# Batch loops of two attention stages written out as straight code in a decoder layer

## The edit

Each `Fori` over batches, two in SyncE's programs and two in each of the other four engines', becomes a Python loop. The body is then emitted once for each batch, and `b` is a number: waits are on constants, and there is no register and no jump. All ten places have the same edit:

```diff
 # self_attention, sync
-            with sp.Fori(1, B) as b:
+            for b in range(1, B):
                 sp.wait_ge(proj_done, at(b, N_PROJ, 0))
                 load_xT(bass.ds(b, 1))
...
 # self_attention, tensor (the same for vector, gpsimd and scalar)
-            with pe.Fori(0, B - 1) as b:
+            for b in range(0, B - 1):
                 batch(b, True)
             batch(B - 1, False)
...
 # cross_attention_and_experts, sync
-            with sp.Fori(1, B) as b:
+            for b in range(1, B):
                 sp.wait_ge(v_done, at(b, K_TILES, 0))
...
 # cross_attention_and_experts, tensor (the same for vector, gpsimd and scalar)
-            with pe.Fori(0, B - 1) as b:
+            for b in range(0, B - 1):
                 batch(b)
             last_batch(B - 1)
```

More of the change, by code:

```diff
@@ L494, in _ @@
                 job(0, j)
-            with dve.Fori(0, B - 1) as b:
+            for b in range(0, B - 1):
                 batch(b, True)
@@ L555, in _ @@
                 rope_sines(0, i)
-            with pool.Fori(0, B - 1) as b:
+            for b in range(0, B - 1):
                 batch(b, True)
@@ L635, in _ @@
                 copy_turned(0, i)
-            with act.Fori(0, B - 1) as b:
+            for b in range(0, B - 1):
                 batch(b, True)
```

## The computation

```python
x = _layernorm(x + attn(x))           # 32 heads of 64, 8 KV heads, rope, causal window of 128, sinks
x = _layernorm(x + xattn(x, ctx, lens))  # 16 heads of 16; ctx is (4, 1601, 256)
x = _layernorm(x + ffn(x))            # 64 experts, top 8, plus a shared expert

# inside xattn, for each batch b:
q = rms_norm(x @ w_q.T + b_q, g_q)
k, v = rms_norm(ctx_txt @ w_k.T + b_k, g_k), ctx_txt @ w_v.T + b_v
k_img, v_img = rms_norm(ctx_img @ w_k_img.T + b_k_img, g_k_img), ctx_img @ w_v_img.T + b_v_img
out = (attention(q, k_img, v_img) + attention(q, k, v, kv_mask)) @ w_o.T + b_o
```

## Baseline

| what | value |
|---|---|
| median of 3 runs | 1285.24 us (1285.01 to 1287.51) |
| profiled execution, its own time | 1284.31 us |
| its span in the profile | 1282.5 us |
| mean granted TensorE clock | 0.979 |
| TensorE matmuls busy | 1168.6 us, 91% of the span |
| VectorE busy | 920.2 us, 72% |
| ScalarE busy | 644.5 us, 50% |
| GpSimd busy | 445.3 us, 35% |
| queue q8, instructions | 59 packets, 0.97 MB |
| queue q14, instructions | 49 packets, 0.40 MB |
| instructions in the span | 24491 |

### Profiler output for the unedited kernel

One profiled execution on the slowest core, in us unless ns is written; L12 is line 12 of the kernel. 1 busy time (PEld: TensorE's weight loads), 2 busy tenths in 40 slices (PEclk: granted clock), 3 DMA queues, 4 the chain that ended last, 5 costly groups with the idle time before them and its releaser, 6 DMA issues.

```text
span 1282.5 us, 24491 instructions
## 1 busy us (share of the span) xinstructions
PE 1168.6 (91%) x7948; PEld 746.2 (58%) x7948; DVE 920.2 (72%) x1820; ACT 644.5 (50%) x1541; POOL 445.3 (35%) x586
## 2 busy tenths in 40 slices
PE   6999989999877899897998979988999999999997
PEld 3555555555466544574446634566444788888885
DVE  5866867758738778586877777687786777777776
ACT  1632723714605556692667746685676333333331
POOL 4655655546616400350004400053000343344333
PEclk9999999999988999998999989999899999999999
DMA  8000000000000100001000010000101333333311
GB/s 338 10 9 1 16 0 0 16 0 18 30 1 1 52 2 2 2 2 54 1 2 2 1 54 2 1 2 1 41 1 61 121 116 110 102 112 114 115 60 44
DMA packets 24376, 51.86 MB, mean 40 GB/s; under 512 B 4168, under 2 KB 8202, under 8 KB 24140
## 3 DMA queue, kind: packets, MB, share of 16 engines
q1 hardware_dynamic: 21788, 40.72, 9.9%
q10 hardware_dynamic: 2480, 9.77, 2.0%
HBM read 49.16 MB, written 1.32 MB: 39 GB/s over the span
## 4 chain that ended last, share of the span: by engine, by line
PE 52%; issue 8%; DVE 6%; ACT 3%; POOL 2%; DVEq 0%; POOLq 0%; ACTq 0%
PE outs L1588 8%; PE xscore L1568 8%; PE wide L846 7%; PE wide L1535 6%; PE wide L872 4%; PE outs L846 3%; PE xturn L846 3%; PE xscore L872 3%; PE wide L1435 3%; PE wide L1466 2%; ACT probs L2167 2%; PE xscore L1435 1%; DVE mx_part L1863 1%; DVE qTx L1888 1%; ACT kTx L2116 1%
## 5 line engine op out<-in xcount | busy, mean ns | idle before, releaser
L2167 ACT ACTIVATE probs<-xscore 128x512 f32<-128x512 f32 (+1 forms) x416 | 225.2, 593 | 118.5 <-PE xscore L1568 116.4
L1863 DVE TENSOR_REDUCE mx_part<-wide 128x1 f32<-128x448 f32 x352 | 197.9, 616 | 22.5 <-PE wide L1535 21.6
L1113 POOL TENSOR_TENSOR act_w<-prod,mix_w 128x512 f32<-128x512 f32 x66 | 107.0, 1622 | 183.8 <-DVE prod L1017 183.8
L1568 PE MATMUL xscore<-qTx,kTx 128*128 128x256 bf16 (+1 forms) x832 | 137.6, 283 | 23.5 <-DVE qTx L1888 13.5
L1588 PE MATMUL outs<-probs,v 128*32 128x256 f32 (+2 forms) x1792 | 143.9, 396 | 0.1
L598 ACT ACTIVATE probs<-score,negm 128x128 f32<-128x128 f32 (+1 forms) x256 | 104.1, 419 | 59.8 <-DVE negm L391 57.5
L1568 PEld LDWEIGHTS xscore<-qTx,kTx 128*128 128x128 bf16 (+1 forms) x832 | 64.1, 100 | 120.0 <-ACT probs L2167 79.1
L542 POOL TENSOR_TENSOR probs<-probs,rden 128x256 f32<-128x256 f32 (+1 forms) x128 | 103.6, 839 | 58.8 <-DVE rden L407 58.8
L513 POOL TENSOR_TENSOR y_sin<-hT,sin 128x256 f32<-128x256 f32 x80 | 91.5, 1163 | 76.5 <-DVE hT L434 76.3
L1535 PE MATMUL wide<-kTx,qT 128*128 128x448 bf16 (+1 forms) x448 | 108.5, 343 | 2.2 <-ACT v L2157 1.9
L846 PE MATMUL wide<-h_parts,w_parts 128*128 128x512 f32 x420 | 103.6, 394 | 0.5 <-DVE gated L1009 0.5
(11 more groups left out here) (199 smaller groups left out, 2328.7 us busy)
## 6 DMA issues: line engine op xcount, KB each, us to landing
mix_w<-mix_rows SPq DMA_DIRECT2D x66, 256.0 KB, 3.3
weights<-in_pairs SPq DMA_DIRECT2D x33, 384.0 KB, 3.1
ctxT<-in_ctxT SPq DMA_DIRECT2D x3, 1601.0 KB, 6.8
shared<-in_qkv_wT ACTq DMA_DIRECT2D x3, 1024.0 KB, 10.0
w_out<-in_out_wT ACTq DMA_DIRECT2D x1, 2048.0 KB, 19.6
ctxT<-in_ctxT ACTq DMA_DIRECT2D x1, 1601.0 KB, 20.5
b_qkv<-in_qkv_b ACTq DMA_DIRECT2D x3, 512.0 KB, 11.0
xT<-in_xT SPq DMA_DIRECT2D x4, 256.0 KB, 2.8
```

Source lines behind the costliest of these rows:

```text
L1113: self.nc.gpsimd.tensor_tensor(self.act_w[:, par, :], self.prod[:, par, :], self.mix[c][:, slot, :], ALU.mult)\
L1568: mm = nc.tensor.matmul(score[pair][0:n, e * T:(e + 1) * T], kT[:, g * GH + j, t * P:t * P + n], qT[:, g % 2, j, :], start=True, stop=True)
L1863: nc.vector.tensor_reduce(mx_part[:, q, e, c - 1:c] if c else mx[:, q, e, 0:1], max_bank(g, i)[:, 0:cols], AX_X, ALU.max).then_inc(mx_read ...
L2167: nc.scalar.activation(probs[0:n, m % 6, :, :].rearrange("p e t -> p (e t)"), score[pair][0:n, :], ACT.Exp).then_inc(exp_done, 1)
```

## Forecast, written ahead of the run

It took TensorE to nearly fill both attention stages, with cross-attention's jumps on the path. From 1285.24 us it took 7.0 us for two jumps and 1.7 us for register waits, giving 1276.5 us; predicted 1276 us, range 1270.5 to 1280 us.

## Timing with the edit

About level: a run takes 0.49% less time than it did.

| | before | changed |
|---|---|---|
| median | 1285.86 us (1285.01 to 1287.94, 5 runs) | 1279.76 us (1278.41 to 1281.30, 5 runs) |
| ratio | | 0.9951, 95% interval 0.9936 to 0.9966 |
| profiled execution, its own time | 1284.31 us | 1279.76 us |
| its span | 1282.5 us | 1277.7 us |
| mean granted TensorE clock | 0.979 | 0.979 |

The kernel is faster by 6.1 us (by the ratio 6.3 us).

The account below looks back on a forecast made before the run.

Parts of the forecast that it names:

- The jump back of the cross-attention loops costs 3.5 us: Ends of cross-attention loop passes: 5.42 us across a jump against 1.94 us at the exit; two jumps removed give 7.0 us.
- one jump: Cross-attention, end of a loop pass: one jump back costs 3.48 us, all on the path.
- Nothing in self-attention: Self-attention loops: TensorE, VectorE and the others ran across the same kind of jump without a gap, so no gain counted.
- Register waits are worth 1.7 us: Group edges of three looped batches: 0.07 us per handoff, about two per group, four groups, 1.7 us as an estimate.
- The joined steps: Where a batch's end meets the next one's keys, through VectorE, ScalarE and GpSimd: perhaps one to three us more.
- It adds only code: Both attention stages: two more copies of each body are added; every matmul, reduction and activation stays as it is.
- The rival, a fetch stall in the longer straight code: Six written-out bodies: one 3.5 us fetch stall in each adds 21 us, giving 1297 us; chance of slower 0.03.

## Review

### Why the prediction was right in direction and a third too large

**The jump back of the cross-attention loops costs 3.5 us: right, and this is the main cause of the measured outcome.** The prediction read 5.42 us from the transposes of the maxima to the first score matmul across a jump, and 1.94 us where the loop falls through, and took the difference twice, 7.0 us. In the changed kernel the distance is 1.85 us. At the second jump it had been 5.62 us, a little more than was counted. Loops cut so that one of two jumps went away lost exactly the piece at the end of that pass (1.97 us from the transposes to the score matmul there) and kept one of 3.68 us at the other; that kernel took 1280.9 us against 1285.5 us on its chip. Writing out both stages took the kernel from 1285.86 us to 1279.76 us. That lies just inside the upper end of the forecast's range, 1280 us; the range was not drawn for the loss that used it up, and that it still held is luck.

**Which engine stands still: the prediction left it at "one jump", and the chain of waits named VectorE alone.** With VectorE's loop alone written out the ratio was 0.9998 (0.9981 to 1.0015) and the distance was still 5.42 us, since TensorE stood still by itself beside it. With TensorE's and VectorE's loops both written out it fell to 1.85 us, ratio 0.9966 (0.9950 to 0.9982). ScalarE's standstill, hidden in time in which it waits for TensorE anyway, then stuck out by about 0.4 us. TensorE's loop alone was not tried.

**Nothing in self-attention: right.** With only self-attention's loops written out the ratio was 0.9999 (0.9982 to 1.0016). Why its jumps are free was not tried. In the trace of the kernel before, one pass of VectorE's loop has 205 instructions in self-attention and 477 in cross-attention, those of its sequencer included; for TensorE it is 464 matmuls and 552 weight loads against 1212 and 1509. The page "Runtime: NRT & Kernel Launch" of the Trainium skill, section "Instruction fetch mechanics", says that a taken branch to code outside the two blocks of 256 instructions which most engines hold (2048 instructions in all on TensorE) must wait for a fetch, while straight code is fetched ahead. By that rule the bodies of self-attention can stay within reach, TensorE's in cross-attention cannot, and VectorE's 477 fall on three blocks unless they begin close to the start of one. The traces agree with the outcome: VectorE stood still for 3.8 us and TensorE for 4.4 us at a jump of cross-attention, and neither at one of self-attention. No run here changed the length of a body, so the reason is not shown.

**Register waits are worth 1.7 us: right in kind, somewhat small.** By the starts of the same matmuls the group edges of one batch became shorter by about 0.8 us (0.15 us from the transposes of the maxima to the turned outputs, 0.08 us from there to the next, 0.26 us before the projection of the queries), 2.4 us for three batches. The joined steps, for which the prediction held out one to three us more, gave about 0.14 us a batch where the clock stayed up (53.65 us for 53.79 us).

**"It adds only code", and every matmul stays as it is: this is the step that failed.** The sum let every matmul keep its length, and left the granted clock out. In the joined steps TensorE has three gaps of 1.16, 1.09 and 1.24 us within about 7 us; in the changed kernel they were 1.16, 1.01 and 1.32 us. Behind them the clock fell to 1.2 GHz for 3.4 us in each of three batches, in both profiled executions, and the joined steps took 1.35 to 1.47 us longer, 4.3 us in all. In the eleven profiled batches in which TensorE still ran a cross-attention loop, with the same gaps to within 0.1 us, it did not fall there once. With two of the three gaps filled with idle transposes it fell in no batch: 53.65 us for 55.1 us from the projection of the queries to the output projection, and 1273.99 us for the kernel, ratio 0.9899 (0.9870 to 0.9928).

In the three batches that had been loop passes, the changed kernel gained 4.6 us in the traces. With the 4.3 us put back that is 8.9 us, close to the prediction's sum of 8.7 us. The agreement is partly chance: at the end of the first pass the slow stretch of the clock was 10.2 us long before and 6.8 us in the changed kernel, which no term held. Outside these batches a start 1.7 us later and 1.9 us of gain, most of it where the clock was low for a shorter time, nearly cancel.

The gaps alone don't bring the fall about: a batch with constant waits and the same gaps (1.16, 1.02 and 1.32 us), behind two looped batches, kept its clock at 1.00 throughout, and with TensorE's and VectorE's loops written out alone it fell in one batch of three. What orders all these batches is a distance in time: from the moment at which the clock had last come back to full speed, behind the previous end of a pass, to the start of the sixteen transposes behind the third gap. It was 88.5 to 89.0 us in the seven batches with a fall and 89.3 to 91.2 us in the fourteen without. So the traces point to where in time the gaps land, which constant waits shift by a fraction of a microsecond; the batches of the changed kernel are 150.0 us long each, so that what happens in one comes back at nearly the same place in the next. No run moved the steps in time alone, so this cause is not shown. It also bears on the filling: with two gaps filled the distance was 88.7 us in the first batch, which had no fall although every batch without filling fell at such a distance. In the other two it was 89.9 and 90.3 us, and they may have kept their clock for that reason alone. That the filling helps by itself rests on this one profiled batch.

**The rival, a fetch stall in the longer straight code: it did not come.** In the changed kernel no piece of the size of a jump was added: the largest "issue" pieces of its chain in cross-attention are those that the looped kernel has as well, 5.88 us in each joined stretch, and the instruction queues moved 1.30 MB instead of 1.37 MB.

### What to carry to other kernels

A loop's jump back is free or costs 3.5 us, and the trace tells which: compare the distance between the last matmul of a pass and the first of the next across the jump with the same distance where the loop falls through. Write out the loops of all engines that stand still there: VectorE's alone gave nothing here. Then look at the granted clock of the stretches that the change did not touch, before and after, and if it has fallen behind a row of short gaps, try idle transposes in them: here the kernel with them took about 6 us less, as much again as the change gave, of which 4.5 us were read from the joined steps.

### What the runs showed of the hardware

- A jump back cost VectorE 3.8 us and TensorE 4.4 us of standstill, at the same time. The page "Advanced Engine Details and Errata" of the Trainium skill, section "Control Flow Timing", gives about 0.11 us for a compare-and-branch; the loop's exit does not contradict it (from the transposes to the score matmul 1.94 us, and 1.85 us with only self-attention's loops written out, which is also what it takes without a loop), and the taken jump is far from it: 3.5 us on the path.
- The granted clock fell behind gaps of TensorE none of which was longer than 1.32 us, and stayed at the lower level for about 3.4 us. With transposes of the identity in two of the gaps it stayed at 2.4 GHz in three batches of three. Short gaps were not enough by themselves: the same ones, to within 0.1 us, brought no fall in fourteen other batches.
- At the end of every pass, loop or none, the clock falls behind the 3.05 us in which TensorE waits for the maxima. With the jump, part of the slow stretch passed while TensorE stood still (from about 595 to 598.2 us); without it nearly all of it falls on work. It also lasted differently, 10.2 us at the first jump of the kernel before and 6.8 us there in the changed kernel. So from these transposes to the next the two passes behind removed jumps became shorter by 3.70 us (28.37 to 24.67) and 2.46 us (27.17 to 24.71), rather than by 3.5 us each.
- The landing of the first loads moved the start of the steady part by up to 5.7 us between profiled executions, nearly as much as the change is worth.
